# Expert rows that carry weight and token, added to the output by indirect transfers, with all shared tiles ahead of the experts

### What is the reference?

```python
def cond(hidden, ids, down_w, down_b, up_w, up_b, ln_g, ln_b):   # adapter of the batch
    z = relu(hidden @ down_w[ids] + down_b[ids])
    y = hidden + z @ up_w[ids] + up_b[ids]
    return layernorm(y) * ln_g[ids] + ln_b[ids]

def ffn(x, gate_w, gate_b, sh_w1, sh_b1, sh_w2, sh_b2, ew1, eb1, ew2, eb2):
    probs = softmax(x @ gate_w + gate_b)
    values, indices = top_k(probs, 2)
    values = values / (values.sum(-1) + 1e-9)
    moe = sum over e of weight[e] * (gelu(x @ ew1[e] + eb1[e]) @ ew2[e] + eb2[e])
    return x + gelu(x @ sh_w1 + sh_b1) @ sh_w2 + sh_b2 + moe

out = x + ffn(cond(x, ids, ...), ...)
```

### What does the change do?

The order of tiles becomes sixteen shared tiles and then the 39 expert tiles. The rows in `xs_sorted` are four words longer: the two weights of the token (as a difference and the second weight), its first expert and its number; empty slots carry a number out of bounds. An expert tile picks its weight for each row (`select`, VectorE), GpSimd weighs the bias (`weigh_bias`), the evacuation applies the weight, and two indirect transfers with an add put the rows on the output in DRAM (`add_rows`), in place of the store to `ys_sorted`, the gathers and the final adds. The shared tiles store the output first. A tile's pair of adds waits for the pair before, and the rows of tile n + 4 are loaded once pair n has landed. Five weight units instead of eleven are split in the first stage, thirteen instead of seven beside the shared tiles. The scatters are no longer spread over the steps of a loop and no longer wait for all residual sums.

```diff
-GR = 16
-
-
-NS = 9
-KINDS = ["s"] * NS + ["e"] * NX + ["s"] * (B - NS)
+RW = D + 4
+NOWHERE = 1 << 20
+
+
+KINDS = ["s"] * B + ["e"] * NX
 NK = len(KINDS)
-FE, LE = NS, NS + NX - 1
+FE = B
 
 
 UNITS = [(NE, 0), (NE, 1)] + [(e, m) for e in range(NE) for m in range(2)]
 NU = len(UNITS)
-UNIT_STEP = [0, 1, 3, 5, 7, 9, 11, 13, 15, 17, 18]
+UNIT_STEP = [0, 1, 4, 9, 14]
 U1 = len(UNIT_STEP)
 STEPS = max(B + 6, UNIT_STEP[-1] + 3)
 PACE, LOW = 4, 4
-SCATTERS = (3, 3, 2, 2)
-
-
-def batch_of(k):
-    return k if k < FE else k - NX
 
 
 def act_splits(k, c):
 
-    return KINDS[k] == "s" and (c == 3 or c == 1 and k > FE)
+    return KINDS[k] == "s" and c == 3
...
-        xs_d = nc.dram_tensor("xs_sorted", (SLOTS, D), F32, kind="Internal").ap()
-        ys_d = nc.dram_tensor("ys_sorted", (SLOTS, D), F32, kind="Internal").ap()
+        xs_d = nc.dram_tensor("xs_sorted", (SLOTS, RW), F32, kind="Internal").ap()
...
         acc = sb("acc", [P, NT, D], F32)
-        xl = sb("xl", [P, NT, D], F32)
+        xl = sb("xl", [P, NT, RW], F32)
...
         stage = [stage01[:, 0, :], stage01[:, 1, :], ereg[:, 0:2048], ereg[:, 2048:4096]]
-        xg = ereg[:, 0:1024].rearrange("p (s j d) -> p s j d", s=2, j=2)
+        xg = xl[:, 0:8, :].rearrange("p (s j) d -> p s j d", s=4)
+        b2w = xl[:, 8:16, 0:D].rearrange("p (s j) d -> p s j d", s=4)
...
             def load_tile_x(k):
                 n = k - FE
                 sp.wait_ge(v_etab, 1)
-                if n >= 2:
-                    sp.wait_ge(p_t, n - 1)
+                if n >= 4:
+                    sp.wait_ge(d_add, 32 * (n - 3))
                 sp.wait_ge(d_sc, 16 * 2 * NT)
-                sp.dma_start(xg[:, k % 2, :, :], xs_d[n * TS:(n + 1) * TS, :].rearrange("(j p) d -> p j d", p=P)).then_inc(d_xg[k % 2], 16)
+                sp.dma_start(xg[:, k % 4, :, :], xs_d[n * TS:(n + 1) * TS, :].rearrange("(j p) d -> p j d", p=P)).then_inc(d_xg[k % 4], 16)
...
-                if m == 0:
+                elif m == 0:
...
-            def store_rows(k):
-                n = k - FE
-                sp.wait_ge(v_yo, n + 1)
-                sp.dma_start(ys_d[n * TS:(n + 1) * TS, :].rearrange("(j p) d -> p j d", p=P), yo[:, k % 2, :, :]).then_inc(d_ys[k % 2], 16)
-
-            def store_out(i):
-                sp.wait_ge(v_fin, FIN_AT[i])
-                sp.dma_start(out[i // 2, (i % 2) * P:(i % 2 + 1) * P, :], acc[:, i, :]).then_inc(d_out, 16)
+            def store_out(b):
+                sp.wait_ge(v_acc, b + 1)
+                sp.dma_start(out[b].rearrange("(j p) d -> p j d", p=P), acc2(b)).then_inc(d_out, 16)
...
-                if k == FE - 1:
+                if k == FE - 2:
                     for kk in (FE, FE + 1):
                         load_tile_x(kk)
                         load_weights(kk, 0)
-                elif FE <= k <= NK - 3 and KINDS[k + 2] == "e":
+                        load_params(kk)
+                        load_weights(kk, 1)
+                if 2 <= k < FE + 2:
+                    store_out(k - 2)
+                if FE <= k <= NK - 3:
                     load_weights(k + 2, 0)
                     load_tile_x(k + 2)
-                if k == FE - 1:
-                    load_params(k + 1)
-                if FE - 1 <= k <= NK - 3:
-                    if KINDS[k + 1] == "e":
-                        load_weights(k + 1, 1)
-                    if KINDS[k + 2] == "e":
-                        load_params(k + 2)
-                if k >= 1 and KINDS[k - 1] == "e":
-                    store_rows(k - 1)
-                for i in FIN.get(k, ()):
-                    store_out(i)
-            for i in FIN["end"]:
-                store_out(i)
-            sp.wait_ge(d_out, 16 * NT)
+                if FE < k <= NK - 2:
+                    load_weights(k + 1, 1)
+                if FE <= k <= NK - 3:
+                    load_params(k + 2)
+            sp.wait_ge(d_out, 16 * B)
+            sp.wait_ge(d_add, 32 * NX)
...
             pool.wait_ge(v_pos, 1)
-            pool.wait_ge(d_zero, 16 * len(CLEARS))
-            pool.wait_ge(q_acc, B)
-            rows = iter([(i, q) for i in range(NT) for q in range(2)])
-            for step in range(4 * FE):
-                for i, q in itertools.islice(rows, SCATTERS[step % 4]):
+            pool.wait_ge(v_meta, 3)
+            for i in range(NT):
+                for q in range(2):
                     pool.indirect_dma_start(xs_d, bass.IndirectOffsetOnAxis(pos[:, q, i:i + 1], 0), xl[:, i, :], None).then_inc(d_sc, 16)
 
-            def gather(i):
-                pool.wait_ge(d_ys[LE % 2], 16 * ((NX - 1) // 2 + 1))
-                pool.wait_ge(d_ys[(LE - 1) % 2], 16 * ((NX - 2) // 2 + 1))
-                if i >= GR:
-                    pool.wait_ge(v_fin, FIN_AT[i - GR])
-                pool.wait_ge(d_sc, 16 * 2 * NT)
-                for q in range(2):
-                    pool.indirect_dma_start(yg[:, i % GR, q, :], None, ys_d,
-                                            bass.IndirectOffsetOnAxis(pos[:, q, i:i + 1], 0)).then_inc(d_g[i % GR], 16)
-
-            for k in range(LE + 1, NK + 1):
-                for i in gathers_after(k):
-                    gather(i)
-            for i in range(NT):
-                if i not in G_AT:
-                    gather(i)
+            def weigh_bias(k):
+                n = k - FE
+                pool.wait_ge(v_sel, n + 1)
+                wait_params(pool, k)
+                if n >= 4:
+                    pool.wait_ge(v_yo, n - 3)
+                for j in range(2):
+                    pool.tensor_scalar(b2w[:, k % 4, j, :], b2t[:, k % 3, :], wsel[:, k % 4, 0, j:j + 1], None, ALU.mult).then_inc(q_b2w, 1)
+
+            def add_rows(k):
+                n = k - FE
+                pool.wait_ge(v_yo, n + 1)
+                if n:
+                    pool.wait_ge(d_add, 32 * n)
+                for j in range(2):
+                    pool.indirect_dma_start(out_rows, bass.IndirectOffsetOnAxis(xg[:, k % 4, j, D + 3:D + 4].bitcast(I32), 0), yo[:, k % 2, j, :],
+                                            None, bounds_check=B * S - 1, oob_is_err=False, compute_op=ALU.add).then_inc(d_add, 16)
+
+            pool.wait_ge(d_sc, 16 * 2 * NT)
+            weigh_bias(FE)
+            pool.wait_ge(d_out, 16 * B)
+            for k in range(FE + 1, NK):
+                weigh_bias(k)
+                add_rows(k - 1)
+            add_rows(NK - 1)
...
+            dve.wait_ge(v_own, next(own))
+            dve.memset(xl[:, 24:32, D + 3:D + 4].bitcast(I32), NOWHERE).then_inc(v_zero, 1)
...
                 dve.tensor_tensor(wt[:, 1, :], rw[:, 1, :], rw[:, 3, :], ALU.mult).then_inc(v_wt, 1)
+                dve.wait_ge(v_wt, 2)
+                dve.wait_ge(d_zero, 16 * len(CLEARS))
+                dve.tensor_tensor(xl[:, :, D:D + 1], wt[:, 0, :].unsqueeze(2), wt[:, 1, :].unsqueeze(2), ALU.subtract).then_inc(v_meta, 1)
+                dve.tensor_copy(xl[:, :, D + 1:D + 2], wt[:, 1, :].unsqueeze(2)).then_inc(v_meta, 1)
+                dve.tensor_copy(xl[:, :, D + 2:D + 3], ixf[:, :, 0:1]).then_inc(v_meta, 1)
...
                     n = k - FE
-                    wait_params(dve, k)
+                    dve.wait_ge(q_b2w, 2 * n + 2)
                     if n >= 2:
-                        dve.wait_ge(d_ys[k % 2], 16 * (n // 2))
-                    dve.scalar_tensor_tensor(yo[:, k % 2, :, :], Y[k % 2][:, :].rearrange("p (j d) -> p j d", j=2), pr[:, 10:11],
-                                             bc(b2t[:, k % 3, :].unsqueeze(1), [P, 2, D]), ALU.mult, ALU.add).then_inc(v_yo, 1)
-
-            def finish(i):
-                k = i // 2 if i // 2 < FE else i // 2 + NX
-                wait_gathered(dve, i)
-                wait_evacuated(dve, k)
-                dve.wait_ge(v_wt, 2)
-                dve.scalar_tensor_tensor(acc[:, i, :], yg[:, i % GR, 0, :], wt[:, 0, i:i + 1], acc[:, i, :], ALU.mult, ALU.add).then_inc(v_own, 1)
-                dve.wait_ge(v_own, next(own))
-                dve.scalar_tensor_tensor(acc[:, i, :], yg[:, i % GR, 1, :], wt[:, 1, i:i + 1], acc[:, i, :], ALU.mult, ALU.add).then_inc(v_fin, 1)
+                        dve.wait_ge(d_add, 32 * (n - 1))
+                    for j in range(2):
+                        t = dve.scalar_tensor_tensor(yo[:, k % 2, j, :], Y[k % 2][:, j * D:(j + 1) * D], wsel[:, k % 4, 1, j:j + 1],
+                                                     b2w[:, k % 4, j, :], ALU.mult, ALU.add)
+                    t.then_inc(v_yo, 1)
+
+            def select(k):
+
+                n = k - FE
+                pr = prm_of(k)
+                dve.wait_ge(d_xg[k % 4], 16 * (n // 4 + 1))
+                wait_params(dve, k)
+                if n >= 4:
+                    dve.wait_ge(q_b2w, 2 * (n - 3))
+                dve.scalar_tensor_tensor(wsel[:, k % 4, 0, :].unsqueeze(2), xg[:, k % 4, :, D + 2:D + 3], pr[:, 11:12],
```

(89 more changed lines are left out.)

### Where does the old version spend its time?

One profiled execution on the slowest core, in us unless ns is written; L12 is line 12 of the kernel. 1 busy time (PEld: TensorE's weight loads), 2 busy tenths in 40 slices (PEclk: granted clock), 3 DMA queues, 4 the chain that ended last, 5 costly groups with the idle time before them and its releaser, 6 DMA issues.

```text
span 864.0 us, 16073 instructions
## 1 busy us (share of the span) xinstructions
PE 712.5 (82%) x5800; PEld 622.6 (72%) x5800; DVE 547.0 (63%) x1183; ACT 362.8 (42%) x626; POOL 207.0 (24%) x185
## 2 busy tenths in 40 slices
PE   1346466636399976999999999999999999999883
PEld 1235355535288865899999999999999898888762
DVE  2588888875878852655555555555555555546665
ACT  1443333343477742444444444444444444445330
POOL 2133333420388870000000000000000000017775
PEclk9985655556699997999999999999999999999996
DMA  9878665535268437777777777777777777514554
GB/s 297 271 255 294 210 198 194 168 131 177 84 207 301 180 141 247 237 255 251 255 253 253 244 260 255 253 254 255 257 256 256 253 259 253 190 40 142 152 149 137
DMA packets 82464, 188.42 MB, mean 218 GB/s; under 512 B 14802, under 2 KB 57298, under 8 KB 69970
## 3 DMA queue, kind: packets, MB, share of 16 engines
q1 hardware_dynamic: 74354, 164.58, 56.9%
q0 software_dynamic: 6144, 16.79, 6.2%
q10 hardware_dynamic: 1888, 6.03, 1.9%
HBM read 143.79 MB, written 43.58 MB: 217 GB/s over the span
## 4 chain that ended last, share of the span: by engine, by line
PE 51%; POOL 15%; issue 7%; DVE 2%; DMA 2%; ACT 1%; POOLq 0%; SPq 0%; ACTq 0%
PE H L1044 24%; PE Y L1075 24%; POOL xs_sorted L489 9%; POOL xl L498 6%; PE T L1062 2%; DMA xl<-ys_sorted,pos 1%; PE H L1004 0%; DMA ys_sorted<-ereg 0%; DMA ereg<-xs_sorted 0%; DMA xs_sorted<-xl,pos 0%; ACT hl L570 0%; ACT hh L570 0%; PE T L994 0%; DVE wreg L822 0%; PE T L966 0%
## 5 line engine op out<-in xcount | busy, mean ns | idle before, releaser
L607 ACT ACTIVATE hf<-H,prm_t 128x256 f32<-128x256 f32 x312 | 158.6, 560 | 244.6 <-PE H L1044 236.6
L1044 PE MATMUL H<-ereg,wreg 128*128 128x256 f16 x1872 | 212.3, 274 | 2.8 <-issue 2.8
L1075 PE MATMUL Y<-wreg,hh 128*128 128x256 f16 x1248 | 206.5, 273 | 0.0
L1044 PEld LDWEIGHTS H<-ereg,wreg 128*128 128x128 f16 x1872 | 183.8, 98 | 25.4 <-issue 3.2
L498 POOL DMA_INDIRECT xl<-ys_sorted,pos x64 | 64.9, 1013 | 468.0 <-DMA ys_sorted<-ereg 448.9
L1075 PE MATMUL Y<-wreg,hl 128*128 128x256 f16 x624 | 170.1, 273 | 0.0
L1075 PEld LDWEIGHTS Y<-wreg,hh 128*128 128x128 f16 x1248 | 122.1, 98 | 13.7
L897 DVE TENSOR_SCALAR hh<-hf,prm_t 128x512 f16<-128x512 f32 x156 | 75.9, 486 | 78.4 <-ACT hf L607 73.6
L899 DVE SCALAR_TENSOR_TENSOR hl<-hf,prm_t,hh 128x512 f16<-128x512 f32 x156 | 117.2, 751 | 5.6
L1044 PE MATMUL H<-xTh,wsh 128*128 128x256 f16 x512 | 94.8, 286 | 12.7 <-ACT hf L607 7.0
L1075 PE MATMUL Y<-wsh,hh 128*128 128x256 f16 x512 | 88.9, 281 | 10.8 <-DVE hl L899 10.8
(11 more groups left out here) (170 smaller groups left out, 793.1 us busy)
## 6 DMA issues: line engine op xcount, KB each, us to landing
wreg<-w_split SPq DMA_DIRECT2D x78, 1024.0 KB, 5.1
ereg<-xs_sorted SPq DMA_DIRECT2D x39, 256.0 KB, 5.3
ys_sorted<-ereg SPq DMA_DIRECT2D x39, 256.0 KB, 4.5
ereg<-in_w SPq DMA_DIRECT2D x8, 1024.0 KB, 6.5
stage<-in_w SPq DMA_DIRECT2D x8, 1024.0 KB, 6.3
w_split<-wreg SPq DMA_DIRECT2D x7, 1024.0 KB, 4.4
wreg<-in_vecs SPq DMA_DIRECT2D x16, 384.0 KB, 4.2
ereg<-in_b SPq DMA_DIRECT2D x39, 128.0 KB, 4.1
```

The lines of the kernel that those rows point to most:

```text
L607: act.activation(hf[:, c, half * 256:(half + 1) * 256], H[c][:, half * 256:(half + 1) * 256], ACT.Gelu_apprx_tanh, bias=pr[:, ch:ch + 1], ...
L1044: t = pe.matmul(H[c][:, half * 256:(half + 1) * 256], W[0][h][:, q * 1024 + col:q * 1024 + col + P], v[:, q * 256:(q + 1) * 256], start=i ...
L1075: t = pe.matmul(Y[k % 2][:, j * D:(j + 1) * D], hx[:, k % 2, ch * 256 + j * P:ch * 256 + (j + 1) * P], W[1][h][:, ch * D:(ch + 1) * D], st ...
```

### What were the times without the change?

| | |
|---|---|
| time, median of 3 runs | 865.46 us (863.19 to 867.17) |
| profiled execution | 865.82 us, span 864.0 us |
| TensorE matmul busy | 712.5 us, 82% |
| VectorE busy | 547.0 us, 63% |
| ScalarE busy | 362.8 us, 42% |
| GpSimd busy | 207.0 us, 24% |
| DMA | 188.42 MB, mean 218 GB/s |
| mean granted TensorE clock | 0.886 |

### What was expected?

TensorE was taken to set the pace wherever matmuls run, so gains come from its waits: 30 + 10.5 + 14 = 54.5 us, giving 811 us, taken as 810 us, between 785 and 850, with 0.86 for faster.

### Did it help?

Faster: a run takes 6.5% less time than it did.

The kernel takes 809.12 us (median of 4 runs, 808.33 to 812.79) against 866.32 us for the kernel before in the same comparison: ratio 0.9352, 95% interval 0.9312 to 0.9392. The prediction was 810 us.

A forecast was written before the change was run, and what follows sets the result against it.

The forecast's parts named there:

- The first step: At the start: six of eleven weight splits leave, 5 us of VectorE each, 30 us; they hide beside the shared tiles.
- The second step: Where the experts begin: TensorE's 10.5 us wait for the sorted rows goes, with the scatters beside sixteen shared tiles.
- The third step: At the end: TensorE's 10.8 us wait for VectorE and the gathers outlasting the matmuls go, 14 us in all.
- The price of a pair of adds: In the expert tiles: a pair of accumulating transfers takes 7 us, issue included, judged from the landing of plain ones.
- The prediction's two limits for a pair: In the expert tiles: a pair stays under 10.9 us, and loading tile n + 4 leaves it some 10 us.
- The strongest way to a slower time: In the expert tiles: a pair takes about 13 us, 39 tiles lose 2 us each, 78 us; ends near 888 us.

### Why was the prediction right, and where its steps were not?

The main cause of the measured outcome, 866.32 to 809.12 us, is that TensorE waits less, at unchanged matmuls. Half of it lies in the first stage: with eleven weight units put back there, and all else as in the changed kernel, it took 838.2 us, 29 us more. The other half, 28 us, lies behind it: TensorE's idle time between the positions of the rows and its last matmul fell from 28.5 to 6.2 us and its busy time from 599.0 to 592.4 us, because the granted clock no longer fell to 0.64 and 0.91 around the gaps; 1 us was given back behind the last matmul. This half comes from the order of tiles: with the order alone changed in the kernel before, the last matmul ended at 823 instead of 855 us, of which 2.4 us were earlier positions; the rest is as much as idle and busy time fell by in the changed kernel, 28.9 us. What the order costs is the return of the rows behind the last matmul, and the adds take that away.

The prediction named the right places, but its sum of 54.5 us came out (the span fell by 57.0 us) partly by luck, since errors inside two of its three terms cancelled.

- The first step said that six weight units leave the start, at an estimated 5 us of VectorE each, and put 30 us on that. The 30 us were right (the positions came 29.1 us earlier), the ground only in part. VectorE's busy time until the positions fell from 166.19 to 144.91 us, 21.3 us, or 3.5 us for a unit: a unit's short instructions took 0.15 to 0.28 us, less than the 0.3 us that the estimate took from all of VectorE's instructions. The rest were waits in the chain. TensorE's last logits came 22.8 us earlier (200.3 to 177.5 us) while VectorE's busy time up to them fell by 14.8 us only. Behind them, before, VectorE took these logits only at 209.9 us, after the last two units, and half of the first tile's first matmul stood until then, 9.9 us in all; now TensorE goes on at once. 3.5 us of that went back between this point and the positions (17.3 us before, 20.9 us after), mostly because the whole of that matmul now stands there, 7.6 us instead of 4.6 us.
- The same step said that the moved units hide beside the shared tiles, one to a tile. They do: in the changed kernel one shared tile follows another each 10.7 us with a unit beside it (the first pieces of the second matmul at 208.78, 219.48 and 230.18 us in the chain), of which the unit's own transposes on TensorE are 0.22 us, and the kernel with the units back in the start is slower by the whole 29 us.
- The second step said that the 10.5 us wait for the sorted rows goes, because the 64 scatters get sixteen tiles instead of nine to hide beside. It is gone. With the 2.8 us that TensorE then waited for the first expert tile's low part, TensorE stood 13.4 us at this place before and stands 1.6 us now, so the term was a little small: 11.8 us of idle time, and with it most of the 2.0 us by which the busy time fell outside the end. The order alone, tried in the kernel before, took this wait away as well.
- The third step put 14 us on the end, for a 10.8 us wait of TensorE and a shorter end. The wait went. The end did not get shorter: 10.0 us behind the last matmul against 9.0 us before. The last add had landed 6.6 us behind the last matmul, about as expected; what stood behind that for another 3.2 us was GpSimd's DRAIN at the end of the program, which the prediction did not count. The rest of this term came from the clock instead: in the stage behind the experts the kernel before had 718 matmuls busy for 83.05 us; at the 0.1092 us of an expert tile's (10.48 us for 96) they would take 78.4 us, 4.6 us less. With the idle time, 10.95 us in that stage before against 0.64 us in the expert stage now, and the 1.0 us given back, that makes 13.9 us: the 14 us of the prediction, by another sum.
- The price of a pair of adds was taken as 7 us, issue included. It measured 7.6 us in the median, 4.6 to 9.8 us from pair to pair: an issue of 1.6 us, 0.3 us between the two, and 6.0 us to land from the start of the second. The figure was near, but not its ground: the landing of the plain gathers (2.9 us) was read in a quieter stage. In the quiet end of the changed kernel the adds, too, landed in 2.7 to 3.7 us; in the expert stage, beside the weight loads, 6.0 us. With plain writes in place of the adds a pair takes 1.0 + 0.3 + 4.6 = 5.9 us by the medians, so of the 7.9 us that the same sum gives with the add, the add itself is 2.0 us. It cost about 1 us of the time at most, as the kernel with plain writes took 808.12 us.
- The prediction's two limits for a pair were the right ones: it must land within the 10.92 us of a tile, and early enough for the rows of the tile four ahead, for which it left the pair 10 us. Both were met, but narrowly. The load of these rows starts as the pair lands and takes 4.5 us; it mostly came about 2 us before its transpose, and once, after two pairs with a landing of 7.7 us each, 0.6 us too late. GpSimd waited twice for the pair before, 3.0 us at that place and 2.0 us at the end. The Trainium skill, "DMA: Bandwidth & Descriptors", section "Rules for kernel authors", says that an accumulating transfer reads its destination and writes it later, that another write in between is lost, and that one should wait for the earlier one's semaphore: this is why the pairs are serial, since both experts of a token add to one row. No run here leaves that wait out.
- The strongest way to a slower time, a pair chain longer than a tile, was real in its mechanism, and its size was near: with two pairs for each tile the kernel took 933.33 us, 3.3 us more for each of 38 tiles, and TensorE waited 87.7 us for tile loads that wait for an earlier pair.

The order of tiles is no gain of its own: tried alone in the kernel before, it took 913.24 us, because 89 us of gathers and final adds then stand behind the last matmul. The adds to the output pay by spreading that work over the 39 expert tiles, beside matmuls.

### What carries over to other kernels?

Count TensorE's idle stretches at the start, at the change of stage and at the end, and look for the work that each waits for; here, moving that work beside matmuls which already set the pace was worth the whole wait, and the clock that followed. An ordered chain of accumulating transfers hides while a link of it, from the first issue to the last landing, stays below the time of a tile, and while the buffers that a link frees are filled again before they are needed; measure both in the traffic of their stage and not from a plain transfer in a quiet one. A step that moves a collection of results to the end is only as good as the way in which the results come back.

### What did the runs show of the hardware that I had not expected?

An indirect transfer of 128 KB with an add kept GpSimd 1.62 us and landed 6.0 us after its issue began, against 1.00 us and 4.6 us for the same transfer without the add; in the quiet end of the same kernels it was 2.7 to 3.7 us against 2.1 to 2.4 us, so more of the landing goes with the traffic of the stage than with the add. The software queue had 14304 packets against 6816 for nearly the same bytes (16.93 and 16.92 MB). The other 64 of its transfers are plain in both, so a plain one of 128 rows is 6816 / 142 = 48 packets and one with an add (14304 - 64 x 48) / 78 = 144, three times as many; the 25536 packets with two pairs for each tile fit the same two numbers. The 1 MB weight loads, on another queue, slowed with it from 5.1 to 6.7 us to land. The Trainium skill, "DMA: Bandwidth & Descriptors", section "SWDGE vs HWDGE vs iDMA", says that each DMA engine goes round between its queues, and that transfers issued from GpSimd feed other ones than those of SyncE; the slower weight loads agree with that. Why the adds triple the packets, no run here shows.

GpSimd's closing DRAIN ended 3.2 us after the last add had landed (806.8 against 803.6 us), and with plain writes 5.3 us after the last write (806.2 against 800.9 us). What it waits for, no run here shows; it set the end of the span in both.
